# Mixing the relation rows of a node's own edges in the relation stage, a shorter inverse root, and the layer norm's factor and shift on ScalarE

## What was changed

The root starts from a float form of the bit trick, in one operation instead of two. The layer's factor and shift, applied by VectorE with nodes on partitions, become the scale and bias of the ScalarE activation that evacuates the transposed rows. `mix` runs for every block in the relation stage: for blocks 0 to 17 its rows are read back from the relation table by a DMA of the sync queue into two slots behind the relation ring, which shrinks from four blocks to three; blocks 18 to 24 still come from the staging ring. ScalarE no longer waits for a mix before it reuses a staging slot.

```diff
--- before.py
+++ after.py
@@ -1558,10 +1558,8 @@
 
     root, scaled = pair[:, 0, :], pair[:, 1, :]
     m = root.shape[-1]
-    v.tensor_scalar(scaled, var, 0.5, None, ALU.mult)
-    then(v.tensor_scalar(tmp.bitcast(i32), var.bitcast(i32), 1, None, ALU.arith_shift_right))
-    then(v.tensor_scalar(root.bitcast(i32), tmp.bitcast(i32), -1.0, float(0x5F3759DF) - 2.0 ** 31, ALU.mult, ALU.add))
-    then(v.tensor_tensor(scaled, scaled, root, ALU.mult))
+    then(v.tensor_scalar(root.bitcast(i32), var.bitcast(i32), -0.5, float(0x5F3759DF) - 2.0 ** 31, ALU.mult, ALU.add))
+    then(v.scalar_tensor_tensor(scaled, var, 0.5, root, ALU.mult, ALU.mult))
     for n in range(3):
         then(v.tensor_tensor(tmp, root, scaled, ALU.mult))
         if n < 2:
@@ -1620,7 +1618,7 @@
         self.own_twice, self.own_rel = sb("own_twice", [P, NB]), sb("own_rel", [P, NREL, NB])
         self.own_score, self.own_prod = sb("own_score", [P, NB, XH]), sb("own_prod", [P, 4, D])
         self.shared = c.sem("t_shared")
-        self.params = sb("params", [P, 2, 3, HID])
+        self.params, self.gains = sb("params", [P, 2, HID]), sb("gains", [HID, 2, 2])
         self.wo, self.bo = sb("wo", [HID, D]), sb("bo", [P, D])
         self.w_rel, self.w_out = sb("w_rel", [D, NREL + 1, D]), sb("w_out", [D, D])
         self.turned_x, self.turned_all = sb("turned_x", [HID, 2, 4 * P]), sb("turned_all", [P, 4 * P])
@@ -1727,7 +1725,8 @@
         pairs += [(self.a[:, j, :], spread(d[f"L1_gnn_{m}2"].rearrange("h f -> (h f)"), F, HID)) for j, m in enumerate(("asrc", "adst"))]
         for tile, ap in pairs:
             sp.dma_start(tile, ap).then_inc(self.weights, 16)
-        pairs = [(t.params[:, i, j, :], spread(d[f"L1_gnn_{m}{n}"], HID)) for i, n in enumerate("12") for j, m in enumerate(("b", "g", "be"))]
+        pairs = [(t.params[:, i, :], spread(d[f"L1_gnn_b{n}"], HID)) for i, n in enumerate("12")]
+        pairs += [(t.gains[:, i, j:j + 1], d[f"L1_gnn_{m}{n}"].rearrange("(p o) -> p o", o=1)) for i, n in enumerate("12") for j, m in enumerate(("g", "be"))]
         pairs += [(t.wo[:, :], d["L1_gnn_Wo"]), (t.bo[:, :], spread(d["L1_gnn_bo"], D))]
         pairs += [(t.w_rel[:, 0:NREL, :], d["L2_gnn_W"].rearrange("r d o -> d r o")), (t.w_rel[:, NREL, :], d["L2_gnn_W0"]), (t.w_out[:, :], d["L3_gnn_Wo"])]
         for tile, ap in pairs:
@@ -1860,7 +1859,7 @@
         act.wait_ge(self.turned, i + 1)
         if i >= 2:
             act.wait_ge(self.done, SETS[i - 2][-1] + 1)
-        c.nc.scalar.activation(t.turned_x[0:HID, i % 2, 0:m], t.pt[0:HID, 0:m], ACT.Relu).then_inc(self.copied, 1)
+        c.nc.scalar.activation(t.turned_x[0:HID, i % 2, 0:m], t.pt[0:HID, 0:m], ACT.Relu, bias=t.gains[:, layer.number, 1:2], scale=t.gains[:, layer.number, 0:1]).then_inc(self.copied, 1)
         for b in blocks:
             act.wait_ge(self.done, b + 1)
             c.nc.scalar.copy(t.own[:, b, :], t.pr[b % 2][:, 0:F + 2 * HEADS]).then_inc(self.out, 1)
@@ -1880,9 +1879,6 @@
         pass
 
     def dve_last(self, dve):
-        pass
-
-    def dve_mix(self, dve, blocks):
         pass
 
     def dve(self, dve, layer, i):
@@ -1904,6 +1900,18 @@
         self.x_out_dve = c.sem("into_rel_x_out_dve")
         self.tabled = [c.sem(f"into_rel_tabled{q}") for q in range(STAGES)]
         self.mixed, self.mix_step = c.sem("into_rel_mixed"), c.sem("into_rel_mix_step")
+        self.read_back = [c.sem(f"into_rel_read_back{q}") for q in range(2)]
+        at = REL_RING * CAP * D
+        self.back = t.rows[:, :, :].rearrange("p s f -> p (s f)")[:, at:at + 2 * NREL * D].rearrange("p (s f) -> p s f", s=2)
+        self.node_rows = table.rearrange("(r n) f -> n r f", r=NREL)
+
+    def sp(self, sp, layer):
+        sp.wait_ge(layer.summed, sums_through(NB - 2))
+        for b in range(NB - STAGES):
+            sp.wait_ge(self.tabled[b % STAGES], 16 * (b // STAGES + 1))
+            if b >= 2:
+                sp.wait_ge(self.mixed, b - 1)
+            sp.dma_start(self.back[:, b % 2, :].rearrange("p (r f) -> p r f", r=NREL), self.node_rows[b * P:(b + 1) * P, :, :]).then_inc(self.read_back[b % 2], 16)
 
     def pe(self, pe, layer, i):
         c, t, blocks = self.c, self.t, SETS[i]
@@ -1962,7 +1970,6 @@
         rows = self.table.rearrange("(r n) f -> n r f", r=NREL)
         for j, b in enumerate(blocks):
             act.wait_ge(self.tabled[b % STAGES], 16 * (b // STAGES))
-            act.wait_ge(self.mixed, b - STAGES + 1)
             act.wait_ge(self.x_done, k0 + 2 * j + 1)
             c.nc.scalar.copy(t.stage[:, b % STAGES, 0:4 * D], t.pr[0][:, 0:4 * D]).then_inc(self.x_out, 1)
             act.wait_ge(self.x_out, k0 + j + 1)
@@ -1983,17 +1990,14 @@
 
         c, t, v = self.c, self.t, self.c.nc.vector
         then = chained(dve, self.mix_step, b * NREL)
-        total = t.own[:, b, 0:D]
+        total, products = t.own[:, b, 0:D], t.stage[:, b % STAGES, :]
+        if b < NB - STAGES:
+            dve.wait_ge(self.read_back[b % 2], 16 * (b // 2 + 1))
+            products = self.back[:, b % 2, :]
         for r in range(NREL):
-            last = v.scalar_tensor_tensor(total, t.stage[:, b % STAGES, r * D:(r + 1) * D], t.own_rel[:, r, b:b + 1], total, ALU.mult, ALU.add)
+            last = v.scalar_tensor_tensor(total, products[:, r * D:(r + 1) * D], t.own_rel[:, r, b:b + 1], total, ALU.mult, ALU.add)
             then(last)
         dve.nop().then_inc(self.mixed, 1)
-
-    def dve_mix(self, dve, blocks):
-        for b in blocks:
-            if b < MIXED_EARLY:
-                dve.wait_ge(self.x_out, 3 * b + 3)
-                self.mix(dve, b)
 
     def own_products_out(self):
         return self.x_out, 3 * SETS[-1][0] + 2 * len(SETS[-1])
@@ -2015,7 +2019,7 @@
         act.wait_ge(self.turned, i + 1)
         if i >= 2:
             act.wait_ge(self.done, i - 1)
-        c.nc.scalar.activation(t.turned_x[:, i % 2, 0:m], t.pt[0:HID, 0:m], ACT.Relu).then_inc(self.copied, 1)
+        c.nc.scalar.activation(t.turned_x[:, i % 2, 0:m], t.pt[0:HID, 0:m], ACT.Relu, bias=t.gains[:, layer.number, 1:2], scale=t.gains[:, layer.number, 0:1]).then_inc(self.copied, 1)
 
     def act_late(self, act, i, blocks):
         c, t = self.c, self.t
@@ -2054,9 +2057,8 @@
 for _i, _blocks in enumerate(SETS):
     for _lo in range(0, len(_blocks), 2):
         LATE.setdefault(min(_blocks[-1] + 2 + _lo // 2, NB) if _blocks[-1] < NB - 4 else (NB - 1 if _blocks[-1] < NB - 1 else NB), []).append((_i, _blocks[_lo:_lo + 2]))
-MIXED_EARLY = NB - STAGES
 REL_PARTS = [(0, 4), (4, NREL), (NREL, NREL + 1)]
-NORM_STEPS = 12
+NORM_STEPS = 11
 
 
 def triples_of(b):
@@ -2418,15 +2420,11 @@
             then(v.tensor_tensor(own.rearrange("p (h f) -> p h f", h=HEADS), own.rearrange("p (h f) -> p h f", h=HEADS),
                                  t.rden[:, :].rearrange("p (h o) -> p h o", o=1).to_broadcast([P, HEADS, HID]), ALU.mult))
             then(v.tensor_reduce(hid, own.rearrange("p (h f) -> p f h", h=HEADS), AX, ALU.add))
-            then(v.scalar_tensor_tensor(hid, hid, 1.0 / HEADS, t.params[:, self.number, 0, :], ALU.mult, ALU.add))
+            then(v.scalar_tensor_tensor(hid, hid, 1.0 / HEADS, t.params[:, self.number, :], ALU.mult, ALU.add))
 
         def norm(i):
             blocks = SETS[i]
-            at = t.hidden[:, blocks[0]:blocks[-1] + 1, 0:HID]
-            gain, shift = (t.params[:, self.number, j, :].rearrange("p (o f) -> p o f", o=1).to_broadcast([P, len(blocks), HID]) for j in (1, 2))
-            then(norm_set(c, then, t.norm, blocks, lambda b: t.hidden[:, b, 0:HID]))
-            then(v.tensor_tensor(at, at, gain, ALU.mult))
-            v.tensor_tensor(at, at, shift, ALU.add).then_inc(self.normed, 1)
+            norm_set(c, then, t.norm, blocks, lambda b: t.hidden[:, b, 0:HID]).then_inc(self.normed, 1)
         make_hots(0)
         view(0)
         for b in range(NB - 2):
@@ -2444,8 +2442,6 @@
                 self.after.dve(dve, self, SET_DONE[b - 1])
             if b == 1 and enter is not None:
                 enter.dve_late(dve)
-            for _, blocks in LATE.get(b - 1, []):
-                self.after.dve_mix(dve, blocks)
         x, y, z = NB - 3, NB - 2, NB - 1
         at_nodes(x)
         if self.after.closes_early:
@@ -2585,7 +2581,7 @@
         last.then_inc(self.split, 1)
 
 
-REL_RING = 4
+REL_RING = 3
 
 
 class Relations:
@@ -2615,7 +2611,7 @@
             for k in fetched(b):
                 if b >= REL_RING and (k % CAP % SUM_GROUP == 0 or k == fetched(b)[0]):
                     pool.wait_ge(self.summed, groups_through(k - REL_RING * CAP))
-                if b >= REL_RING and k == (b + 1) * CAP - 1 and shared(b):
+                if b >= REL_RING and k == (b + 1) * CAP - 1 and shared(b - REL_RING):
                     pool.wait_ge(self.summed, groups_through((b + 1 - REL_RING) * CAP))
                 landed = self.gathered_last if k >= (NB - 1) * CAP + self.first_lot else self.gathered[b % REL_RING]
```

(4 more changed lines are left out.)

## The computation

```python
# attention layers
h = relu(_ln(_gat(x, W1, asrc1, adst1, b1, src, dst), g1, be1))
h = relu(_ln(_gat(h, W2, asrc2, adst2, b2, src, dst), g2, be2))
return h @ Wo + bo
# _ln
return (x - m) / jnp.sqrt(v + EPS) * g + b
# relational layer
out = x @ W0
h = jnp.einsum('nd,rdo->rno', x, W)          # 8 relations
msg = h[edge_type, src] * edge_weight[:, None]
out = (out + segment_sum(msg, dst)) / deg[:, None]
```

## The kernel as it stood

| | |
|---|---|
| time, median of 3 runs (lowest to highest) | 3344.31 us (3343.5 to 3345.42) |
| the profiled execution's own time | 3343.69 us |
| its span | 3342.1 us |
| VectorE, GpSimd, TensorE busy in the span | 65%, 54%, 63% |
| first layer: last gather issued until | 1616.2 us |
| second layer: first gather, last gather issued until | 1652.4 us, 2182.2 us |
| relation stage: first gather | 2241.1 us |
| one gather of the attention layers (GpSimd busy, mean) | 0.956 us, x806 |
| one step of a mix (VectorE, median) | 0.352 us, x200, from 1819.5 to 2381.8 us |

### One profiled run, no edit

How to read it: one execution, slowest core, us unless ns; L and a number is a source line. 1 busy time by engine, 2 the same in 40 slices (tenths; PEclk the granted TensorE clock), 3 DMA queues, 4 the chain that set the end, 5 groups by cost and what they waited for, 6 DMA issues and landing times.

```text
span 3342.1 us, 42848 instructions
## 1 busy us (share of the span) xinstructions
PE 2121.1 (63%) x14275; PEld 1836.6 (55%) x14276; DVE 2169.4 (65%) x5824; ACT 1245.1 (37%) x1339; POOL 1816.3 (54%) x1791
## 2 busy tenths in 40 slices
PE   2875999999999456666456666643333344554455
PEld 1554999999999344444344444423333333544444
DVE  7997776766768466767567888863433335555555
ACT  1886766676675333333223333310000003222222
POOL 2333222222222577777477777727777767777771
PEclk7987999999999667777677788766666666666667
DMA  2100000000000644444345555422222224444441
GB/s 64 25 1 1 0 0 0 0 0 0 0 0 2 195 131 139 141 139 135 97 136 149 150 153 151 136 66 52 59 59 58 59 57 125 133 132 136 133 121 36
DMA packets 133729, 264.99 MB, mean 79 GB/s; under 512 B 33994, under 2 KB 77622, under 8 KB 133510
## 3 DMA queue, kind: packets, MB, share of 16 engines
q0 software_dynamic: 72208, 188.45, 20.9%
q1 hardware_dynamic: 24678, 50.78, 4.8%
q10 hardware_dynamic: 36692, 23.93, 2.3%
HBM read 235.41 MB, written 27.85 MB: 79 GB/s over the span
## 4 chain that ended last, share of the span: by engine, by line
POOL 33%; DVE 13%; issue 12%; PE 8%; DMA 1%; ACT 1%; ACTq 0%; POOLq 0%; DVEq 0%
POOL t_rows L2200 12%; POOL t_rows L2621 11%; POOL t_rows L2955 10%; DVE t_rows L2400 3%; PE t_sum_ps L2308 2%; DVE t_own L1988 2%; DVE t_onehot L2127 1%; PE t_product_ps L1934 1%; PE t_sum_ps L2642 1%; PE t_sum_ps L3015 1%; DMA t_rows<-rel_table_b,t_rel 0%; DMA t_rows<-kv_table_b,t_src 0%; PE t_small_ps L2994 0%; DVE t_so_far L2371 0%; DVE y_fast L2420 0%
## 5 line engine op out<-in xcount | busy, mean ns | idle before, releaser
L2200 POOL DMA_INDIRECT t_rows<-gat_table,t_src x806 | 770.2, 956 | 327.3 <-issue 242.5
L1238 PE MATMUL hop_ps<-parts,wide 128*128 128x256 f32 x5900 | 713.9, 284 | 4.1 <-DVE parts L1334 2.8
L1238 PEld LDWEIGHTS hop_ps<-parts,wide 128*128 128x128 f32 x5900 | 711.2, 192 | 6.1 <-issue 3.6
L1289 ACT CAST wide<-counts 128x3200 fp32r<-128x3200 fp8e4 x177 | 506.3, 2863 | 230.9 <-PE hop_ps L1238 211.4
L2308 PE MATMUL t_sum_ps<-t_rows,t_onehot 128*128 128x264 f32 x1660 | 466.1, 449 | 101.6 <-DVE t_rows L2400 101.6
L1299 POOL CAST wide<-counts 128x3200 fp32r<-128x3200 fp8e4 x59 | 168.7, 2859 | 580.7 <-PE hop_ps L1238 564.7
L2621 POOL DMA_INDIRECT t_rows<-rel_table_b,t_rel x403 | 385.0, 955 | 181.4 <-issue 179.9
L2308 PEld LDWEIGHTS t_sum_ps<-t_rows,t_onehot 128*128 128x128 f32 x1660 | 370.2, 227 | 181.3 <-issue 104.7
L2955 POOL DMA_INDIRECT t_rows<-kv_table_b,t_src x403 | 384.1, 953 | 137.0 <-issue 121.2
L2642 PE MATMUL t_sum_ps<-t_rows,t_onehot 128*128 128x128 f32 x830 | 151.2, 366 | 291.6 <-DMA t_rows<-rel_table_b,t_rel 291.6
L2642 PEld LDWEIGHTS t_sum_ps<-t_rows,t_onehot 128*128 128x128 f32 x830 | 147.0, 279 | 300.6 <-issue 297.9
(11 more groups left out here) (452 smaller groups left out, 3318.7 us busy)
## 6 DMA issues: line engine op xcount, KB each, us to landing
t_dst_wide<-dst_row SPq DMA_DIRECT2D x72, 544.0 KB, 4.1
t_rows<-gat_table,t_src POOLq DMA_INDIRECT x806
rel_table_b<-t_stage ACTq DMA_DIRECT2D x25, 512.0 KB, 3.4
t_rows<-rel_table_b,t_rel POOLq DMA_INDIRECT x403, 2.5
t_rows<-kv_table_b,t_src POOLq DMA_INDIRECT x403
gat_table<-t_own ACTq DMA_DIRECT2D x10, 520.0 KB, 4.3
kv_table_b<-t_fresh ACTq DMA_DIRECT2D x5, 512.0 KB, 2.9
out<-x SPq DMA_DIRECT2D x6, 256.0 KB
```

The lines of the kernel that those rows point to most:

```text
L1238: last = nc.tensor.matmul(ps[bank][0:columns.shape[-1], 0:2 * D], columns[:, k, :], parts[old][:, k, :], start=(k == 0), stop=(k == NB - 1))
L1289: nc.scalar.copy(wide[b % B][:, :, :], column(b)).then_inc(widened, 1)
L2200: c.nc.gpsimd.indirect_dma_start(t.rows[:, slot(k), 0:FW], None, self.table, bass.IndirectOffsetOnAxis(ap=t.src[:, k:k + 1], axis=0)).then ...
```

## On the chip

The kernel now needs 0.85% less time.

The changed kernel takes 3315.42 us (median of 4 runs, 3313.92 to 3317.37) against 3343.9 us before; the ratio is 0.9915 with a 95% interval of 0.9898 to 0.9932. That is 28.5 us less; 33 had been forecast.

The account below looks back on a forecast made before the run. GpSimd's gathers set the pace wherever nothing holds them; in the second layer they wait for TensorE's sums. Savings of 20 (waits) + 8 (lag behind the last gather) + 5 (norms) = 33 us gave 3311 us, range 3299 to 3327.

Parts of the forecast that it names:

- The step that failed: Second attention layer: 18 mixes, some 56 us of VectorE, leave; about 20 of 25.6 us of gather waiting come back.
- norms that nothing covers: Layer closing chains and uncovered norms: factor and shift fall out, shorter root saves about 0.3 us each; together about 5 us.
- That term: Behind the second layer's last gather: the lag until the sums of block 23 end shrinks by some 8 us.
- a rest at the boundaries: Second layer's set boundaries: TensorE, ScalarE and VectorE wait in turn, which may keep what remains beyond about 20 of 25.6 us.
- its strongest rival: Relation stage: read-backs, chained mixes and three-block ring cost 18 blocks 3 us each, 54 us, giving 3365 us; slower: chance 0.03.

## Afterwards

### Why the total was right and its shares were not

A set is four blocks that are normalised and multiplied together; its boundary is the work from its last gathered rows to the next free place in the ring that GpSimd gathers into. A mix is eight VectorE steps that add a block's own relation rows.

**Main cause.** The change takes VectorE work out of the loop that paces the second layer's gathers, and out of the work behind its last gather; both of its parts do so. The lighter norms alone (shorter root, factor and shift moved to ScalarE) took 18.2 us off the kernel before (3325.8 against 3343.98 us), the moved mixes alone 13.7 us (3330.27 us), and both together 28.5 us (3315.42 us). Of the 29.3 us between the two profiled spans, 14.05 are in the second layer's gathers, 9.3 between its last gather and the first of the relation stage, and 5.4 ahead of the first layer, between the layers and behind the last gather of all.

In the table, stand-ins are steps of the same form and number as the mixes, on scratch data, put at the mixes' old places in the second layer.

| kernel | three sets of four blocks, us | VectorE busy in them, us | VectorE's wait for gathered rows, us |
|---|---|---|---|
| before | 264.52 | 219.4 | none |
| norms alone | 258.89 | 214.8 | none |
| mixes moved alone | 259.42 | 185.8 | 27.3 |
| both (the change) | 255.84 | 181.7 | 30.0 |
| both, stand-ins for the mixes | 255.91 | 214.6 | 0.3 |
| mixes moved alone, stand-ins for them | 261.35 | 218.5 | none |

**The step that failed: 56 us of mixing leave the layer, its load on VectorE falls to the first layer's, and so about 20 of the 25.6 us of waiting come back.** The load was right (83 to 68 us of 100), the inference was not: with the mixes moved alone the gathers' waits for TensorE's sums fell only from 25.6 to 18.5 us. In the changed kernel VectorE idles 10 us per set for rows that are still being gathered. With 51 us of stand-ins in the changed kernel the layer's gathers took 515.21 us instead of 514.81, and the waits for sums stayed at 11.0 us. In the changed kernel that load fits into VectorE's idle time between two boundaries. What counts there is the chain at a boundary: from landed rows through weights, norm, `Wo` product, second norm, relation products and sums to the next free slot, 44.8 us in the trace after (2006.4 to 2051.2 us). The ring holds two blocks: in these 44.8 us GpSimd issues 34 gathers, which take it 42.7 us, and waits for the rest.

**Why norms count there.** A layer's norm is 0.26 us shorter in its root, the one behind it about 0.2 us (2.09 to about 1.9), and factor and shift take 0.88 us off VectorE, while ScalarE's activation grows from 590 to 773 ns: 0.26 + 0.2 + 0.88 - 0.18 makes 1.2 us for each boundary. Between the two kernels with moved mixes that is what a set gains: (259.42 - 255.84) / 3 = 1.2 us. Beside the mixes, where VectorE's own work was the limit, the lighter norms gained (264.52 - 258.89) / 3 = 1.9 us a set; VectorE's busy time fell by 1.5 us of that. The forecast had counted such savings only in norms that nothing covers, about 5 us in all, and not at the five boundaries. The groups of ScalarE, before and after (us in all, mean ns):

```profile
L2018 ACT ACTIVATE t_turned_x<-t_turn_ps 64x512 f32<-64x512 f32 x5 | 3.0, 590 | 50.9 <-PE t_turn_ps L1916 50.9
```

```profile
L2022 ACT ACTIVATE t_turned_x<-t_turn_ps,t_gains 64x512 f32<-64x512 f32 x5 | 3.9, 773 | 44.0 <-PE t_turn_ps L1924 44.0
```

**What the mixes cost.** Two things. Behind the last gather sixteen of their steps, 6.3 us, stand in the closing chain: moving them alone took the idle time there from 58.9 to 51.7 us, and putting stand-ins back made it 57.2 (from 49.6) and 59.8 (from 51.7). That term was forecast at 8 us and measured 7 to 8. In the layer they fill VectorE's slack: with them, or with stand-ins, VectorE waits for gathered rows 0.3 us in three sets at most, and what comes on top lengthens the sets. With the old norms the stand-ins took the time from 3330.27 back to 3342.02 us, with the new ones from 3315.42 to 3323.72. The real mixes made three sets 3 us longer than the stand-ins did (264.52 against 261.35 with the old norms, 258.89 against 255.91 with the new). The traces show part of it, a hand-off of 0.2 us behind each pair of mixes that stand-ins do not have, six in three sets, 1.3 us. With the new norms VectorE also waits 0.6 us more for transposed rows (7.4 against 6.8) and 0.6 us more for ScalarE's own weights (4.2 against 3.6); whether these follow from the hand-offs was not isolated. No wait that would couple the mixes to ScalarE shows: in the second layer before, ScalarE's list of waits holds no mix, and no mix waited for ScalarE.

**Why the parts do not add up.** A set takes the longer of two loops: VectorE's own cycle of four blocks, or the gathers and the boundary chain behind them. The chain that ends last shows which. In the changed kernel one set, 1965.88 to 2051.19 us, is 32 gathers (40.5 us) and the boundary (44.8 us), and with the mixes moved alone it is built alike. Before, with the norms alone, and in both kernels with stand-ins, the chain over a whole set holds no gather. So before, the cycle is the longer one. The lighter norms shorten both, the moved mixes only the cycle, and then the chain is left. So each part alone gains something that the other would have gained as well, 3.4 us (18.2 + 13.7 - 28.5).

**What held.** The layer kept about half of its waiting, 11.1 of 25.6 us, as a rest at the boundaries had been allowed for; it was mis-sized by 6 us (14 instead of 20). The relation stage took the mixing, the read-backs and the shorter ring at no cost, its gathers 505.70 us against 506.55, so the loss of 54 us that the forecast had named as its strongest rival did not come. The other norms gave 1.9 us ahead of the first layer, 1.2 between the layers and 2.3 at the end: 5.4 us against about 5. The first of these is not clear of its scatter: the four kernels with the new norms began the first layer's gathers between 1104.0 and 1106.5 us, the three with the old ones between 1106.0 and 1107.6.

**What was luck.** The forecast gave the moved mixes 28 us and the norms 5; alone they measured 13.7 and 18.2. The total came out near because a missed gain of the norms stood in for an overrated one of the mixes.

The Trainium skill, on the page "ScalarE: Activation LUTs" in the section "What ACT_TABLE_LOAD costs", says that each per-partition operand for scale or bias adds about 93 ns to an activation. Two of them would by that add 186 ns, an estimate; the trace agrees with 183 (590 to 773 ns).

**Still open:** which part of the boundary can give up the last 11 us. In the trace after the chain at a boundary is some 2 us longer than the 34 gathers that the ring allows meanwhile, and the gathers wait that long each time; which work to take off it is not shown. Putting the relation products behind the sums made the changed kernel 54 us slower, because the next block's rows were then laid out too late, with waits of VectorE of up to 12.2 us; taking the second norm off the boundary was not tried. Not isolated either is what makes the real mixes 3 us dearer in three sets than stand-ins.

### What to carry to other kernels

An engine's busy share in a stage tells how much it does, not how much of it is waited for. Look up when the pacing engine waits: if its waits come at a fixed place once per set, what is worth shortening is the chain through that place, and work elsewhere on the same engine is free until its slack is used up. Here 51 us of stand-in work off the chain cost the gathers 0.4 us, and 1.2 us on it came back at every set. The chain that ends last tells the two cases apart: over a whole set it holds gathers in the one and none in the other. Stand-ins of equal length, put where the removed work was, show which of the two a change removed.

### What the runs showed of the hardware

An activation of 64x512 values out of PSUM took 590 ns with fixed scale and bias and 773 ns with both read per partition; at 64x256 it was 377 and 560 ns. The added 183 ns were the same at both widths.

Eighteen reads of 512 KB from the table that the relation stage's gathers read, issued from 2179.6 to 2541.6 us, did not slow these gathers (2214.8 to 2720.5 us): they took 505.70 us against 506.55 without the reads. From 2300 to 2700 us GpSimd was busy 303.39 us against 303.09 before, with the DMA share at 0.29 instead of 0.23.
